# Expert steps of a fused attention and mixture-of-experts layer: all four of a pair of tiles in the next pair's turn

## The chip, the core and the metric

One NeuronCore of a Trainium2 chip. The metric is the device time of one execution in microseconds, the median over several runs. The engines are named as in the profile: PE (TensorE matmuls), PEld (its weight loads), DVE (VectorE), ACT (ScalarE), POOL (GpSimd), SP (SyncE, which issues DMAs).

## What is computed

4096 tokens of 64 channels. First banded self-attention with 4 heads inside rows of 64 tokens, then a layer in which a graph attention over 262,144 random edges decides which two of four experts each token uses:

```python
x = x + attention(_ln_c(x), w_in, b_in, w_out, b_out, band=16)      # rows of 64, 4 heads of 16
t = to_tokens(x)
xn = _ln_t(t)
h = (xn @ W_gat).reshape(M, HEADS, NUM_EXPERTS)                     # router features
...                                                                 # softmax over incoming edges, sum of messages
scores = layernorm(agg).reshape(M, HEADS, NUM_EXPERTS).mean(1)
topk_s, topk_i = top_k(scores, 2); w = softmax(topk_s)
for ei in range(NUM_EXPERTS):
    g = where(topk_i == ei, w, 0.0).sum(-1)
    hh = gelu(xn @ W1[ei] + b1[ei])                                 # 64 -> 128
    out = out + g[..., None] * (hh @ W2[ei] + b2[ei])               # 128 -> 64
t = t + out
```

The expert outputs don't depend on the edges, only their weights g do. The kernel computes all four experts for every token, keeps the outputs in `y_all`, and weights them at the end.

## The kernel before

The work has four stretches. Each engine has one instruction list, written out by hand; semaphores tie the lists together, and each engine takes its own list strictly in order.

**Attention turns with sorting beside them.** The tokens are 32 tiles of 128, taken in 8 *pairs* (turns 0 to 7) of 4 tiles each. In a turn PE computes scores (L857 and L862), transposes the exponentials (L875), multiplies by the values (L883), transposes the attention output (L894), applies the output projection (L899), transposes the next pair's normalized tokens (L830), and makes the next pair's queries, keys and values (L837, L838, L841). DVE subtracts the maxima (L1256, L1257), divides by the sums (L1266, L1269), adds the projection to the residual (L1279, which reads L899's result), makes the second layer norm (L1280 to L1287), adds the value bias (L1237, which reads L841's result), and between all that it sorts the edges: at ten places of each turn, `sort_on()` puts in a share of the sort (L1141, L1142: minimum and maximum). The shares are set when the program is built, so DVE's order is fixed. ACT does the exponentials (L669), copies results out of PSUM (L654, L672, L676, L687), scales keys (L659, L661) and does the experts' gelu (L632). At the end of a turn PE transposes the normalized tokens (L917) and ACT copies them to the token buffer `tT`.

**Expert steps.** A step is one expert for one pair: on PE `first_layer` (L790, two float32 matmuls, which the trace records as four), on ACT the gelu (L632), on PE `second_layer` (L801, four matmuls, eight records; for experts 0 and 2 with a bias row L796 ahead of it). After experts 1 and 3 ACT copies two experts' outputs to `y_all` (L637). On PE the first layer of a step is issued ahead of the second layer of the step before, so that ACT's gelu of the one runs beside PE's second layer of the other. There are 8 x 4 = 32 steps. Turns 1 to 7 hold two steps each: experts 0 and 1 of an even pair in the turn behind it, experts 2 and 3 in the turn after that (L887 to L891 of PE's `pair`, by `k`). The token buffer of even pairs therefore lives for two turns, and `tT` has two halves. The odd pairs' tokens are kept in `tT_late` (L686).

**The late steps.** The other 18 steps come from the list `LATE_STEPS`: four directly behind the turns, one ahead of the merge's first transpose, the others inside and behind the merge, by two tables:

```python
SHARE, OUT_SHARE, BACK_SHARE = (4, 1), (0, 0, 0, 0, 0, 1, 1), (1, 1, 1, 1, 1, 1, 5)
```

**The merge.** The 128 partitions' sorted lists are merged in 7 stages. In each stage PE turns the keys twice ("out" and "back", L957, two transposes of 128x128), ACT and DVE each copy half of the result back to SBUF (ACT L438, L439, L721; DVE L440, L441, L1344), and DVE goes on with minima and maxima. DVE tells PE by `to_turn` (L1358, L1369), PE answers by `turned`. After each transpose PE and ACT have that transpose's share of late steps.

**Edges.** The sorted edges go to DRAM, SP loads them, POOL gathers 136 x 128 node records one column at a time (L604) from 340 to 497 us, and DVE, PE and ACT work on them in 8 groups, with DVE waiting for a group's records in L1486. The first groups also hold a histogram for the last node (DVE L1224, PE L783), for which PE has to have reached L965 behind the merge. Then come the weights, the gated sum over `y_all` (L391 to L394) and the output.

Of the kernel before, what the change touches and what calls it, by code (L numbers as in the profile page):

```python
# [28 lines left out]
P = 128  # L29
# [5 lines left out]
EXPERTS, FF = 4, 128  # L35
# [11 lines left out]
UTOK = UNIT * P  # L47
PAIRS = UNITS // 2
# [56 lines left out]
def build(nc, x, edges, w_in_t, w_out_t, w_gat, w1, w2, b2row, cols, rows, ident, band, iota, out):  # L105
    with ExitStack() as ctx:
        def sb(name, shape, dt=F32):
            return ctx.enter_context(nc.sbuf_tensor(name, shape, dt))
# [68 lines left out]
        tT_late = sb("tT_late", [P, PAIRS // 2, UTOK])  # L177
# [9 lines left out]
        tT = [dense[:, i * UTOK:(i + 1) * UTOK] for i in (3, 4)]  # L187
# [234 lines left out]
        DONE = 2 * (PAIRS - 1)  # L422
        LATE_STEPS = [(PAIRS - 2, e) for e in (2, 3)] + [(u, e) for u in range(1, PAIRS, 2) for e in range(EXPERTS)]
        SHARE, OUT_SHARE, BACK_SHARE = (4, 1), (0, 0, 0, 0, 0, 1, 1), (1, 1, 1, 1, 1, 1, 5)
        assert sum(SHARE) + sum(OUT_SHARE) + sum(BACK_SHARE) == len(LATE_STEPS)
        assert DONE + len(LATE_STEPS) == PAIRS * EXPERTS

# [195 lines left out]
        def _(act):  # L623
# [16 lines left out]
            def late_expert(j):  # L640

                if j < len(LATE_STEPS):
                    gelu(DONE + j, LATE_STEPS[j][1])

            def late_out(j):

                u, e = LATE_STEPS[j]
                if e % 2 == 1:
                    experts_out((DONE + j) // 2, u, e // 2)

# [14 lines left out]
            def pair(i, odd, m, k, more):  # L665

                for c in range(2):
                    act.wait_ge(sc_cen, 2 * i + c + 1)
                    nc.scalar.activation(es[c], s1[c], ACT.Exp, scale=HD ** -0.5).then_inc(e_sb, 1)  # L669
                for c in range(2):  # L670
                    act.wait_ge(eT_ps, 2 * i + c + 1)
                    nc.scalar.copy(eT[c], psE[c]).then_inc(eT_sb, 1)  # L672
                if k is not None:
                    gelu(2 * i - 2, 2 * k)
                act.wait_ge(oT_ps, i + 1)
                nc.scalar.copy(oT, psOT).then_inc(oT_sb, 1)  # L676
                if k is not None:
                    gelu(2 * i - 1, 2 * k + 1)
                if more:
                    tokens(i + 1)  # L680
                    queries_keys(i + 1)
                if k is not None:
                    experts_out(i - 1, 2 * m, k)
                act.wait_ge(tT_ps, i + 1)
                if odd:
                    nc.scalar.copy(tT_late[:, bass.ds(m, 1), :].rearrange("p a n -> p (a n)"), psTT)  # L686
                nc.scalar.copy(tT[odd], psTT).then_inc(tT_sb, 1)  # L687
# [10 lines left out]
            def late_steps(j0, j1):  # L698

                for j in range(j0, j1):  # L700
                    late_expert(j + 1)
                    late_out(j)

            late_expert(0)
            late_steps(0, SHARE[0])
# [3 lines left out]
            def evacuate(log_width):  # L709
                plan, mid, turns, at = merge_plan(log_width), 1 << (log_width - 1), 0, SHARE[0]  # L710
                at = SHARE[0] + SHARE[1]
                late_steps(SHARE[0], at)
                for n in STAGES:
                    turns += 1
                    act.wait_ge(turned, turns)
                    flip(nc.scalar, KEYS[plan[n, True]][:, 0:mid], turned_half(log_width, 0), n).then_inc(evac_act, 2)
                    late_steps(at, at + OUT_SHARE[n - 1])
                    at += OUT_SHARE[n - 1]
# [4 lines left out]
                    late_steps(at, at + BACK_SHARE[n - 1])  # L723
                    at += BACK_SHARE[n - 1]
# [48 lines left out]
        def _(pe):  # L773
# [19 lines left out]
            def second_layer(n, e):  # L793
# [12 lines left out]
            def late_tokens(u):  # L806

                return tT_late[:, u // 2, :] if u % 2 else tT[0]

            def late_first(j):  # L810

                if j < len(LATE_STEPS):
                    u, e = LATE_STEPS[j]
                    first_layer(late_tokens(u), e)

            def late_steps(j0, j1):

                for j in range(j0, j1):
                    n, (u, e) = DONE + j, LATE_STEPS[j]
                    if e % 2 == 0:  # L820
                        pe.wait_ge(ffy_sb, n // 2 + 1)
                    pe.wait_ge(ff_sb, n + 1)
                    late_first(j + 1)
                    second_layer(n, e)
# [20 lines left out]
            def router_features(i, odd):  # L845

                turn_wait(pe, tT_sb, i + 1)
                for t in range(UNIT):
                    mm = nc.tensor.matmul(psH[:, 2 * t:2 * t + 2, :].rearrange("p i c -> p (i c)"),
                                          tT[odd][:, t * P:(t + 1) * P], wgat[:, :], start=True, stop=True)  # L850
                mm.then_inc(h_ps, 1)

            def pair(i, odd, k, more):

                turn_wait(pe, qk_sb, i + 1)
# [12 lines left out]
                if k is not None:  # L868
                    router_features(i - 1, 1 - odd)
                    first_layer(tT[0], 2 * k)  # L870
# [25 lines left out]
                tr.then_inc(oT_ps, 1)  # L896
                turn_wait(pe, oT_sb, i + 1)
# [15 lines left out]
                if k is not None:  # L913
                    turn_wait(pe, h_sb, i)
# [9 lines left out]
            pair(0, 0, None, True)  # L924
            pe.wait_ge(parts_ready, 1)
            with pe.Fori(0, PAIRS // 2 - 1) as m:
                pair(2 * m + 1, 1, 0, True)
                pair(2 * m + 2, 0, 1, True)
            pair(PAIRS - 1, 1, 0, False)
# [6 lines left out]
            router_features(PAIRS - 1, 1)  # L936
            late_first(0)
            late_steps(0, SHARE[0])
# [6 lines left out]
            def turn_keys(log_width):  # L945
                plan, turns, at = merge_plan(log_width), 0, SHARE[0] + SHARE[1]
                late_steps(SHARE[0], at)
                for n in STAGES:
                    for where, share in (("out", OUT_SHARE), ("back", BACK_SHARE)):
# [789 lines left out]
```

## Time and profile before

| | us |
|---|---|
| median of 3 runs | 591.64 |
| lowest, highest | 588.84, 592.56 |
| the profiled execution | 588.55 |
| its span in the trace | 586.7 |

The profiled execution's time is 1.85 us longer than the span of its instructions. It lies 3.1 us below the median. In the span, 40 to 250 us hold the turns 1 to 7, 250 to 336 the steps behind them, the counts and the merge, 336 to 500 the gathers, and the rest the last group and the output. "Idle before" in a row is how long the engine stood still ahead of that instruction, with what ended it. PEclk 0.50 is a granted clock of 1.2 GHz, 1.00 is 2.4 GHz.

### The profile page before, as it was taken

The numbers are of one execution on the slowest core, as the hardware profiler recorded it, in microseconds if no ns is written. First come the engines' busy times: TensorE is split into PE (matmuls) and PEld (weight loads), VectorE is DVE, ScalarE is ACT, GpSimd is POOL, SyncE is SP. The second block draws the span as 40 slices with busy tenths as digits, with TensorE's granted clock in tenths as the row PEclk, the third lists the DMA queues.
The fourth block names the chain that finished last, engine by engine and source line by source line (L and its number), as shares of the span: only waits on it lengthen the run. The fifth ranks groups of instructions, "written<-read, shape, count | busy, mean of one in ns | idle before, by whom it ended". The sixth has DMA issues, their size and how long they took to land.

```text
span 586.7 us, 7361 instructions
## 1 busy us (share of the span) xinstructions
PE 326.3 (56%) x2501; PEld 253.5 (43%) x2502; DVE 466.1 (79%) x1157; ACT 160.6 (27%) x241; POOL 183.5 (31%) x203
## 2 busy tenths in 40 slices
PE   2454756473727475686537777776676558514000
PEld 1323544352525353464325565575666547414000
DVE  2989799979899999877777758988876956773596
ACT  2222423242323333222212213244224404400000
POOL 3250202020202000200000067777777777730300
PEclk9765557565665656555555555576778577676555
DMA  8100000000000000013000021010010101000012
GB/s 225 61 1 1 1 1 1 0 1 0 0 0 1 0 0 0 1 14 20 1 1 1 12 27 9 8 9 9 8 10 9 9 8 9 9 6 2 1 25 48
DMA packets 21471, 8.04 MB, mean 14 GB/s; under 512 B 17493, under 2 KB 21045, under 8 KB 21173
## 3 DMA queue, kind: packets, MB, share of 16 engines
q1 hardware_dynamic: 17077, 6.13, 4.7%
q0 software_dynamic: 4352, 1.40, 2.8%
q8 instruction: 21, 0.34, 0.2%
q14 instruction: 21, 0.17, 0.1%
HBM read 5.75 MB, written 1.77 MB: 13 GB/s over the span
## 4 chain that ended last, share of the span: by engine, by line
DVE 45%; POOL 23%; issue 12%; PE 12%; ACT 4%; DMA 1%; SPq 1%; DVEq 1%; POOLq 0%; ACTq 0%
POOL room L604 21%; DVE room L1141 9%; DVE room L1142 9%; PE ps L993 2%; PE ps L801 2%; PE ps L957 2%; DVE y_all L391 2%; ACT L632 2%; PE ps L790 1%; PE ps L899 1%; DVE dense L1257 1%; PE ps L875 1%; DVE vb L1237 1%; DVE mx_a L1256 1%; DVE th L1287 1%
## 5 line engine op out<-in xcount | busy, mean ns | idle before, releaser
L604 POOL DMA_INDIRECT room<-node_records,idx x136 | 138.0, 1014 | 133.3 <-DMA idx<-sorted_src 92.1
L1141 DVE TENSOR_TENSOR room<-room 128x128 f32<-128x128 f32 (+3 forms) x225 | 93.7, 416 | 5.4
L1142 DVE TENSOR_TENSOR room<-room 128x128 f32<-128x128 f32 (+3 forms) x225 | 93.4, 415 | 0.0
L801 PEld LDWEIGHTS ps<-w_sb,hh 128*128 128x128 f32 x256 | 57.7, 321 | 7.3 <-issue 5.2
L576 POOL TENSOR_SCALAR var<-var 128x4 f32<-128x4 f32 x8 | 2.3, 291 | 184.5 <-DVE var L1284 184.5
L801 PE MATMUL ps<-w_sb,hh 128*128 128x64 f32 x256 | 58.2, 407 | 0.0
L993 PE MATMUL ps<-room,dense 128*128 128x144 f32 x272 | 48.0, 345 | 11.7 <-DVE room L1518 11.7
L875 PE MATMUL ps<-idn,dense 128*128 128x128 f32 x64 | 16.9, 418 | 62.7 <-ACT dense L669 62.7
L993 PEld LDWEIGHTS ps<-room,dense 128*128 128x128 f32 x272 | 45.1, 241 | 12.3 <-DVE room L1518 12.3
L875 PEld LDWEIGHTS ps<-idn,dense 128*128 128x128 f32 x64 | 11.2, 212 | 68.5 <-issue 68.5
L735 ACT CAST dense<-room 128x2176 f32<-128x2176 bf16 x8 | 33.6, 4197 | 0.0
L977 PE MATMUL ps<-idn_b,room 128*128 128x128 bf16 x136 | 16.3, 313 | 29.5 <-DVE room L1445 28.3
L1224 DVE TENSOR_TENSOR ohs_lo_a<-room,iota_b 128x1024 bf16<-128x1024 bf16 x29 | 20.0, 689 | 15.9 <-PE ps L783 10.3
L669 ACT ACTIVATE dense<-dense 128x512 f32<-128x512 f32 x16 | 10.1, 630 | 70.2 <-DVE dense L1257 70.2
L632 ACT ACTIVATE hh<-ps,col 128x512 f32<-128x512 f32 x32 | 22.0, 688 | 24.7 <-PE ps L790 24.6
L977 PEld LDWEIGHTS ps<-idn_b,room 128*128 128x128 bf16 x136 | 14.3, 163 | 30.4 <-DVE room L1445 28.8
L957 PE MATMUL ps<-idn,room 128*128 128x128 f32 x28 | 9.6, 448 | 26.5 <-DVEq L1369 15.2
L783 PE MATMUL ps<-ohs_hi_a,ohs_lo_a 128*128 128x32 bf16 x232 | 19.9, 241 | 7.1 <-DVE ohs_hi_a L1225 7.1
L739 ACT ACTIVATE w_exp<-w_gap 128x48 f32<-128x48 f32 x8 | 1.9, 243 | 79.9 <-DVE w_gap L1536 79.9
L783 PEld LDWEIGHTS ps<-ohs_hi_a,ohs_lo_a 128*128 128x128 bf16 x232 | 17.8, 163 | 10.6 <-DVE ohs_hi_a L1225 10.3
L1518 DVE TENSOR_TENSOR room<-ps,msg 128x2448 f32<-128x2448 f32 x8 | 21.7, 2708 | 0.3
L790 PE MATMUL ps<-tT_late,w_sb 64*128 64x256 f32 x64 | 19.6, 711 | 2.7 <-ACT y_all L637 2.7
(292 smaller groups left out, 707.8 us busy)
## 6 DMA issues: line engine op xcount, KB each, us to landing
room<-node_records,idx POOLq DMA_INDIRECT x136, 2.4
room<-edges SPq DMA_DIRECT2D x2, 1024.0 KB, 7.9
x_sb<-x SPq DMA_DIRECT2D x1, 896.0 KB, 6.2
out<-t_sb SPq DMA_DIRECT2D x2, 352.0 KB, 3.2
node_records<-tab SPq DMA_DIRECT2D x1, 320.0 KB, 7.8
out<-t_sb SPq DMA_DIRECT2D x1, 320.0 KB, 2.9
w_sb<-w SPq DMA_DIRECT2D x1, 256.0 KB, 2.9
win<-w_in_t SPq DMA_DIRECT2D x1, 192.0 KB, 2.6
```

The source lines that it names most:

```text
L604: pool.indirect_dma_start(rec_all[:, g * CH + c, :], None, node_dram, bass.IndirectOffsetOnAxis(idx[:, g, c:c + 1], 0)).then_inc(rec_in[g] ...
L632: nc.scalar.activation(hh[:, e % 2, :, :], psF, ACT.Gelu, bias=col[:, COL_B1 + e:COL_B1 + e + 1]).then_inc(ff_sb, 1)
L735: nc.scalar.copy(oh_lo[g % 2], oh_b[:, :, 0:CH].rearrange("p n c -> p c n")).then_inc(oh_cast, 1)
L783: mm = nc.tensor.matmul(psC, ohs_lo[h][:, :, c], ohs_hi[h][:, :, c], start=False, stop=False, skip_group_check=True)
L790: nc.tensor.matmul(psF[:, c, :], w1_sb[rows_, e * FF:(e + 1) * FF], tokens_[rows_], start=True, stop=True).then_inc(ff_ps, 1)
L801: mm = nc.tensor.matmul(psZ[:, 2 * t + c, e % 2, :], hh[:, e % 2, c, t * P:(t + 1) * P], w2_sb[:, e * C:(e + 1) * C], start=False, stop=Tr ...
L875: tr = nc.tensor.transpose(psE[c][:, a, :], ev[:, a, :], idn[:, :])
L977: tr = nc.tensor.transpose(psX[k][:, c - c0, :], oh_b[:, :, c], idn_b[:, :])
L993: mm = nc.tensor.matmul(psD, oh_lo[g % 2][:, c, :], rhs2[:, c, :, :].rearrange("p a b -> p (a b)"), start=c == 0, stop=c == CH - 1, skip_g ...
L1141: v.tensor_tensor(olo, lo, hi, first).then_inc(sort_step, 1)
L1142: v.tensor_tensor(ohi, lo, hi, second).then_inc(sort_step, 1)
L1518: v.tensor_tensor(rhs2, bcast(psHot, 3, MSG), bcast(msg[:, :, :], 2, WIN), ALU.mult).then_inc(rhs2_done, 1)
```

## The change

Each turn from 1 to 7 computes all four experts of the pair before it: `gelu`, `first_layer` and `second_layer` stand four times in the turn, `experts_out` twice. Only the last pair's four steps are behind the turns; the list of late steps, its tables, `late_expert`, `late_out`, `late_first`, `late_steps` and `tT_late` are gone. One token buffer is enough, and the loop over turns 1 to 6 holds one turn instead of two. The lists of DVE, POOL and SP are the same, instruction by instruction. The diff, cut:

```diff
-        tT_late = sb("tT_late", [P, PAIRS // 2, UTOK])
-        tT = [dense[:, i * UTOK:(i + 1) * UTOK] for i in (3, 4)]
+        tT = dense[:, 3 * UTOK:4 * UTOK]
-        SHARE, OUT_SHARE, BACK_SHARE = (4, 1), (0, 0, 0, 0, 0, 1, 1), (1, 1, 1, 1, 1, 1, 5)
...
 @block.scalar
-            def pair(i, odd, m, k, more):
+            def pair(i, experts, more):
+                n = EXPERTS * (i - 1)
...
-                if k is not None:
-                    gelu(2 * i - 2, 2 * k)
+                if experts:
+                    gelu(n, 0)
+                    gelu(n + 1, 1)
                 act.wait_ge(oT_ps, i + 1)
                 nc.scalar.copy(oT, psOT).then_inc(oT_sb, 1)
-                if k is not None:
-                    gelu(2 * i - 1, 2 * k + 1)
+                if experts:
+                    gelu(n + 2, 2)
+                    experts_out(2 * i - 2, i - 1, 0)
                 if more:
                     tokens(i + 1)
+                if experts:
+                    gelu(n + 3, 3)
+                if more:
                     queries_keys(i + 1)
-                if k is not None:
-                    experts_out(i - 1, 2 * m, k)
+                if experts:
+                    experts_out(2 * i - 1, i - 1, 1)
                 act.wait_ge(tT_ps, i + 1)
-                if odd:
-                    nc.scalar.copy(tT_late[:, bass.ds(m, 1), :].rearrange("p a n -> p (a n)"), psTT)
-                nc.scalar.copy(tT[odd], psTT).then_inc(tT_sb, 1)
+                nc.scalar.copy(tT, psTT).then_inc(tT_sb, 1)
...
-            pair(0, 0, None, None, True)
-            with act.Fori(0, PAIRS // 2 - 1) as m:
-                pair(2 * m + 1, 1, m, 0, True)
-                pair(2 * m + 2, 0, m, 1, True)
-            pair(PAIRS - 1, 1, PAIRS // 2 - 1, 0, False)
+            pair(0, False, True)
+            with act.Fori(0, PAIRS - 2) as m:
+                pair(m + 1, True, True)
+            pair(PAIRS - 1, True, False)
...
 @block.tensor
-                if k is not None:
-                    turn_wait(pe, ffy_sb, i)
-                    turn_wait(pe, ff_sb, 2 * i - 1)
-                    first_layer(tT[0], 2 * k + 1)
-                    second_layer(2 * i - 2, 2 * k)
+                if experts:
+                    turn_wait(pe, ffy_sb, 2 * i - 1)
+                    turn_wait(pe, ff_sb, n + 1)
+                    first_layer(tT, 1)
+                    second_layer(0)
                 turn_wait(pe, o_done, 2 * i + 2)
...
                 tr.then_inc(oT_ps, 1)
+                if experts:
+                    turn_wait(pe, ff_sb, n + 2)
+                    first_layer(tT, 2)
+                    second_layer(1)
                 turn_wait(pe, oT_sb, i + 1)
...
                 mm.then_inc(y_ps, 1)
                 if more:
                     tokens(i + 1)
-                if k is not None:
-                    turn_wait(pe, ff_sb, 2 * i)
-                    if more:
-                        turn_wait(pe, var2_done, i + 1)
-                        projections(i + 1)
-                    second_layer(2 * i - 1, 2 * k + 1)
-                elif more:
+                if experts:
+                    turn_wait(pe, ff_sb, n + 3)
+                    first_layer(tT, 3)
+                    turn_wait(pe, ffy_sb, 2 * i)
+                    second_layer(2)
+                if more:
                     turn_wait(pe, var2_done, i + 1)
                     projections(i + 1)
-                if k is not None:
+                if experts:
+                    turn_wait(pe, ff_sb, n + 4)
+                    second_layer(3)
                     turn_wait(pe, h_sb, i)
...
             def turn_keys(log_width):
...
-                        late_steps(at, at + share[n - 1])
-                        at += share[n - 1]
-                assert at == len(LATE_STEPS)
```

PE's list in a turn, from the second layer of expert 0 (or 2) on. Before (L801 second layer, L894 transposes of the attention output, L899 output projection, L830 next tokens, L837 to L841 next projections, L801 the other second layer):

```order
L801 MATMUL ps<-w_sb,hh 128x64 x4
L894 MATMUL ps<-idn,o_sb 128x128 x2
L899 MATMUL ps<-wout,dense 128x128 x2
L346 REGISTER_ALU
L830 MATMUL ps<-idn,xh 128x128 x2
L837 MATMUL ps<-dense,win 128x256
L838 MATMUL ps<-dense,win 128x256
L841 MATMUL ps<-win,dense 64x64 x8
L801 MATMUL ps<-w_sb,hh 128x64 x4
```

After, at the same place (L777 second layer, L851, L860 and L786 the transposes, the output projection and the next tokens, L766 first layer, L772 bias row):

```order
L777 MATMUL ps<-w_sb,hh 128x64 x4
L851 MATMUL ps<-idn,o_sb 128x128 x2
L345 REGISTER_ALU
L766 MATMUL ps<-dense,w_sb 128x256 x2
L777 MATMUL ps<-w_sb,hh 128x64 x4
L860 MATMUL ps<-wout,dense 128x128 x2
L345 REGISTER_ALU
L786 MATMUL ps<-idn,xh 128x128 x2
L345 REGISTER_ALU
L766 MATMUL ps<-dense,w_sb 128x256 x2
L772 MATMUL ps<-b_rows,ones_b 128x512
L777 MATMUL ps<-w_sb,hh 128x64 x4
```

A first layer and a second layer have moved in between the transposes and the output projection; another such pair, with its bias row, stands behind the next tokens, where the projections followed directly before.

PE's list at the beginning of the merge, before (L957 the transposes of a stage, L790, L796 and L801 late steps):

```order
L445 COMPARE_AND_BRANCH
L790 MATMUL ps<-tT_late,w_sb 128x256 x2
L796 MATMUL ps<-b_rows,ones_b 128x512
L801 MATMUL ps<-w_sb,hh 128x64 x4
L957 MATMUL ps<-idn,room 128x128 x4
L790 MATMUL ps<-tT_late,w_sb 128x256 x2
L801 MATMUL ps<-w_sb,hh 128x64 x4
```

After, for the whole merge (L923 the transposes; the loads read how wide the merge has to be):

```order
L909 TENSOR_LOAD cnt_i
L909 ISA x2
L439 COMPARE_AND_BRANCH
L923 MATMUL ps<-idn,room 128x128 x28
L439 UNCONDITIONAL_BRANCH
```

The 28 transposes of the 14 turnings now follow one another on PE, without late steps among them.

## Rows read from the trace of the kernel before

**Rows 1.** windows: PE, PEld, DVE, ACT, POOL busy us (instructions), PE clock, DMA

```profile
40.00:250.00 210.00, 123.90 (x810) 88.06 (x810) 190.37 (x380) 69.11 (x118) 23.25 (x38) 0.59 0.00 0
250.00:336.00 86.00, 56.55 (x213) 38.38 (x211) 66.33 (x281) 20.02 (x44) 0.00 (x0) 0.50 0.07 6
```

**Rows 2.** DVE's waits, 40 to 250 us: total, times, longest

```profile
DVE t_sb L1279 <- PE ps L899: 7.9, 7, 3.5
```

**Rows 3.** timeline of turn 3: start, us, engine, line, [idle before <-releaser]

```profile
114.40 0.69 ACT L632 ACTIVATE hh<-ps,col 128x512 f32<-128x512 f32 x1
114.63 0.36 DVE L1269 TENSOR_TENSOR o_sb<-ps,sm_b 128x64 f32<-128x64 f32 x2
...
115.23 1.22 PE L790 MATMUL ps<-dense,w_sb 64*128 64x256 f32 x4 [0.89 <-ACT hh L632]
...
116.79 1.81 PE L801 MATMUL ps<-w_sb,hh 128*128 128x64 f32 x8
...
118.39 0.63 PE L894 MATMUL ps<-idn,o_sb 128*128 128x128 f32 x2
119.06 0.37 ACT L676 COPY dense<-ps 128x256 f32<-128x256 f32 x1 [3.97 <-PE ps L894]
...
119.58 1.19 PE L899 MATMUL ps<-wout,dense 128*128 128x128 f32 x4 [0.55 <-ACT dense L676]
...
120.91 0.42 DVE L1279 TENSOR_TENSOR t_sb<-ps,t_sb 128x256 f32<-128x256 f32 x1 [3.51 <-PE ps L899]
...
123.66 1.19 PE L837 MATMUL ps<-dense,win 128*128 128x256 f32 x2 [2.46 <-DVE var L1284]
```

**Rows 4.** PE's waits, 40 to 250 us

```profile
PE ps L899 <- ACT dense L676: 3.9, 7, 0.6
```

**Rows 5.** timeline of the tightest turn, where the projections are used

```profile
216.30 1.12 PE L841 MATMUL ps<-win,dense 128*64 128x64 f32 x16
...
218.67 0.86 DVE L1237 TENSOR_TENSOR vb<-ps,row 64x256 f32<-64x256 f32 x2
...
220.53 1.99 PE L862 MATMUL ps<-dense 64*64 64x256 f32 x16
...
225.42 0.69 DVE L1256 TENSOR_REDUCE mx_a<-ps 128x8 f32<-128x512 f32 x1
```

**Rows 6.** timeline of the merge's last stage

```profile
329.63 0.69 PE L957 MATMUL ps<-idn,room 128*128 128x128 f32 x2 [0.97 <-DVEq L1369]
...
330.25 1.23 PE L790 MATMUL ps<-tT_late,w_sb 64*128 64x256 f32 x4
...
330.35 0.35 DVE L1344 TENSOR_SCALAR room<-ps,col 128x128 f32<-128x128 f32 x1 [0.84 <-PE ps L957]
...
331.40 1.97 PE L801 MATMUL ps<-w_sb,hh 128*128 128x64 f32 x8
```

**Rows 7.** PE's waits, 265 to 336 us

```profile
PE ps L957 <- DVEq L1369: 15.2, 7, 3.9
PE ps L957 <- DVEq L1358: 11.3, 7, 1.8
PE ps L790 <- ACT y_all L637: 1.4, 2, 0.7
```

**Rows 8.** timeline where the count begins

```profile
346.97 0.69 DVE L1224 TENSOR_TENSOR ohs_lo_a<-room,iota_b 128x1024 bf16<-128x1024 bf16 x1 [3.96 <-PEq L967]
```

**Rows 9.** DVE's waits, 336 to 587 us

```profile
DVE zr L1486 <- DMA room<-node_records,idx: 12.3, 3, 4.5
```

**Rows 10.** windows: granted clock (PEclk) in three stretches

```profile
97.00:100.50 3.50, 3.39 (x32) 1.85 (x31) 3.42 (x6) 2.58 (x4) 0.54 (x1) 1.00 0.00 0
114.00:122.00 8.00, 5.75 (x28) 4.13 (x25) 4.19 (x12) 2.41 (x5) 0.00 (x0) 0.50 0.00 0
251.20:268.80 17.60, 16.21 (x63) 11.89 (x63) 13.89 (x42) 4.61 (x7) 0.00 (x0) 0.50 0.32 20
```

**Rows 11.** timeline: a first layer at the higher clock

```profile
99.69 0.70 PE L790 MATMUL ps<-dense,w_sb 64*128 64x256 f32 x4
```

More of the change, by code:

```diff
@@ L420, in build @@
         KEYS = [key_a, key_b]
-        DONE = 2 * (PAIRS - 1)
-        LATE_STEPS = [(PAIRS - 2, e) for e in (2, 3)] + [(u, e) for u in range(1, PAIRS, 2) for e in range(EXPERTS)]
-        SHARE, OUT_SHARE, BACK_SHARE = (4, 1), (0, 0, 0, 0, 0, 1, 1), (1, 1, 1, 1, 1, 1, 5)
-        assert sum(SHARE) + sum(OUT_SHARE) + sum(BACK_SHARE) == len(LATE_STEPS)
-        assert DONE + len(LATE_STEPS) == PAIRS * EXPERTS
         def turned_half(log_width, h):
@@ L638, in experts_out @@
                                psZ.rearrange("p i e c -> p i (e c)")).then_inc(ffy_sb, 1)
[L640 to L649, printed above, removed]
             def tokens(i):
@@ L691, in _ @@
             queries_keys(0)
-            pair(0, 0, None, None, True)
-            with act.Fori(0, PAIRS // 2 - 1) as m:
-                pair(2 * m + 1, 1, m, 0, True)
-                pair(2 * m + 2, 0, m, 1, True)
-            pair(PAIRS - 1, 1, PAIRS // 2 - 1, 0, False)
[L698 to L705, printed above, removed]
+            pair(0, False, True)
+            with act.Fori(0, PAIRS - 2) as m:
+                pair(m + 1, True, True)
+            pair(PAIRS - 1, True, False)
+            for e in range(EXPERTS):
+                gelu((PAIRS - 1) * EXPERTS + e, e)
+                if e > 1:
+                    experts_out((PAIRS - 1) * 2 + e - 2, PAIRS - 1, e - 2)
             act.wait_ge(cnt_done, 1)
@@ L709, in evacuate @@
             def evacuate(log_width):
-                plan, mid, turns, at = merge_plan(log_width), 1 << (log_width - 1), 0, SHARE[0]
-                at = SHARE[0] + SHARE[1]
-                late_steps(SHARE[0], at)
+                plan, mid, turns = merge_plan(log_width), 1 << (log_width - 1), 0
                 for n in STAGES:
@@ L716, in evacuate @@
                     flip(nc.scalar, KEYS[plan[n, True]][:, 0:mid], turned_half(log_width, 0), n).then_inc(evac_act, 2)
-                    late_steps(at, at + OUT_SHARE[n - 1])
-                    at += OUT_SHARE[n - 1]
                     turns += 1
@@ L722, in evacuate @@
                                          scale=col[:, COL_SIGN + n:COL_SIGN + n + 1]).then_inc(evac_act, 1)
-                    late_steps(at, at + BACK_SHARE[n - 1])
-                    at += BACK_SHARE[n - 1]
             by_width(act, widest, evacuate)
@@ L791, in first_layer, with second_layer @@
                                      stop=True).then_inc(ff_ps, 1)
-            def second_layer(n, e):
+            def second_layer(e):
                 if e % 2 == 0:
@@ L804, in second_layer @@
                     mm.then_inc(ffy_ps, 1)
[L806 to L824, printed above, removed]
             def tokens(i):
@@ L843, in projections, with router_features @@
                 mm.then_inc(v_ps, 1)
-            def router_features(i, odd):
+            def router_features(i):
                 turn_wait(pe, tT_sb, i + 1)
@@ L849, in router_features, with pair @@
                     mm = nc.tensor.matmul(psH[:, 2 * t:2 * t + 2, :].rearrange("p i c -> p (i c)"),
-                                          tT[odd][:, t * P:(t + 1) * P], wgat[:, :], start=True, stop=True)
+                                          tT[:, t * P:(t + 1) * P], wgat[:, :], start=True, stop=True)
                 mm.then_inc(h_ps, 1)
-            def pair(i, odd, k, more):
+            def pair(i, experts, more):
+                n = EXPERTS * (i - 1)
                 turn_wait(pe, qk_sb, i + 1)
@@ L867, in pair @@
                             mm.then_inc(sc_ps[c], 1)
-                if k is not None:
-                    router_features(i - 1, 1 - odd)
-                    first_layer(tT[0], 2 * k)
+                if experts:
+                    router_features(i - 1)
+                    first_layer(tT, 0)
                 for c in range(2):
@@ L903, in pair @@
                     tokens(i + 1)
-                if k is not None:
-                    turn_wait(pe, ff_sb, 2 * i)
-                    if more:
-                        turn_wait(pe, var2_done, i + 1)
-                        projections(i + 1)
-                    second_layer(2 * i - 1, 2 * k + 1)
-                elif more:
+                if experts:
[4 more added lines that the diff above has]
+                if more:
                     turn_wait(pe, var2_done, i + 1)
                     projections(i + 1)
-                if k is not None:
+                if experts:
+                    turn_wait(pe, ff_sb, n + 4)
+                    second_layer(3)
                     turn_wait(pe, h_sb, i)
@@ L923, in _ @@
             pe.wait_ge(band_ready, 1)
-            pair(0, 0, None, True)
+            pair(0, False, True)
             pe.wait_ge(parts_ready, 1)
[L926 to L929, printed above, removed]
+            with pe.Fori(0, PAIRS - 2) as m:
+                pair(m + 1, True, True)
+            pair(PAIRS - 1, True, False)
             pe.wait_ge(keys_done, 1)
@@ L935, in _ @@
             tr.then_inc(cnt_ps, 1)
-            router_features(PAIRS - 1, 1)
-            late_first(0)
-            late_steps(0, SHARE[0])
+            router_features(PAIRS - 1)
+            first_layer(tT, 0)
+            for e in range(EXPERTS):
+                if e % 2 == 0:
+                    pe.wait_ge(ffy_sb, (PAIRS - 1) * 2 + e // 2 + 1)
+                pe.wait_ge(ff_sb, (PAIRS - 1) * EXPERTS + e + 1)
+                if e + 1 < EXPERTS:
+                    first_layer(tT, e + 1)
+                second_layer(e)
             pe.wait_ge(h_sb, PAIRS)
@@ L945, in turn_keys @@
             def turn_keys(log_width):
-                plan, turns, at = merge_plan(log_width), 0, SHARE[0] + SHARE[1]
-                late_steps(SHARE[0], at)
+                plan, turns = merge_plan(log_width), 0
                 for n in STAGES:
-                    for where, share in (("out", OUT_SHARE), ("back", BACK_SHARE)):
+                    for where in ("out", "back"):
                         turns += 1
```

## The prediction, on record before the changed kernel ran

> **What bounds the kernel now.** I began with busy time by stretch, because the change moves work from one stretch to another. The attention turns (40 to 250 us) keep DVE busy for 190.37 of 210 us, PE for 123.90; in the stretch with the merge (250 to 336) DVE is busy for 66.33 of 86 and PE for 56.55 [rows 1]. DVE is the busiest engine in both. DVE's own instructions are the same list before and after, so only its waits can change. Next, therefore, what DVE waits for in the turns: the out-projection (L1279 on PE's L899), 7.9 us in 7 waits, one in each turn that computes experts [rows 2].
>
> The timeline of one turn shows why L1279 waits [rows 3]. ACT's gelu starts at 114.40, PE takes a first layer at 115.23 (1.22 us), a second layer with its bias row up to 118.60, the transposes of the attention output (L894) at 118.39, and after ACT's copy the out-projection L899 at 119.58 for 1.19 us. DVE starts L1279 at 120.91 after waiting 3.51 us. DVE gave its part (L1269) by 114.99; PE's queue is late, because an expert step stands in it ahead of L894. So in these turns DVE follows PE at this one point, and whatever is put ahead of L899 moves DVE by its full length. Afterwards PE waits for DVE: 2.46 us ahead of the projections L837 [rows 3].
>
> **The change part by part.** Of the 18 expert steps outside the turns, 14 go into the turns, two more in each of seven (turns 1 to 7); the last pair's 4 stay behind the turns. The order of PE shows where the two land: one first layer with one second layer between L894 and L899, the other pair between L830 and L837.
>
> *Between L894 and L899.* A first layer and a second layer without a bias row, one behind the other, are in the merge: L790 starts at 330.25, L801 ends at 331.40 + 1.97 = 333.37, so 3.12 us, and L790 starts 0.62 us after L957's two transposes, which are like L894's [rows 6]. So L899 would start 0.62 + 3.12 = 3.74 us after L894 instead of 119.58 - 118.39 = 1.19 us [rows 3], that is 2.55 us later. This replaces the wait of L899 for ACT's copy, which exists in each of the seven turns (3.9 us in 7) [rows 4]: the copy of 0.37 us now hides beneath the 3.12. ACT holds nothing up: its added gelu (0.69 us) can run while PE is in the second layer (1.81 us) ahead of L894, as its input is there at 116.45. L1279 already waits in every one of the seven turns, so nothing absorbs the delay: 7 x 2.55 = 17.9 us. The bounds of the step: 2.4 us if the register waits and the records' overlaps fall well, 2.8 us if each of the two new register waits costs about 0.1; 16.8 to 19.6 us for seven.
>
> *Between L830 and L837.* A first layer, a bias row and a second layer took 118.60 - 115.23 = 3.37 us [rows 3]. PE is idle for 2.46 us there, so the projections start 0.91 us later against DVE's clock. Who waits for them: DVE's L1237, and, through ACT, the scores L862. In the tightest turn L841 ends at 217.42 and L1237 starts at 218.67, 1.25 us of cover; the scores end at 222.52 and DVE reads them from 225.42, 2.90 us of cover [rows 5]. Both covers hold, the first with 0.34 us to spare. Cost zero; without the cover it would be a wait of up to 0.91 us in some turns. The fourth step's second layer stands where one stands today, behind the projections. The last turn has no projections; there all of it stands ahead of L917, whose result DVE reads only after more sorting.
>
> *What goes from the merge.* Here a gain would have to come from. But PE reaches each of the 14 transposes early: it waited for DVE at all of them, 15.2 and 11.3 us in 7 and 7 waits, and for nothing but 1.4 us of ACT's besides [rows 7]. DVE's 0.84 us there is the length of two transposes and a signal [rows 6], with no step in front of them. Taking the steps away leaves this as it is: zero. Behind the merge five steps run on, and DVE's first count waits 3.96 us for PE's queue; that goes. But later DVE waits 12.3 us in 3 waits for the gathered records of the last groups [rows 8, 9], so what it gains at 347 us it waits for there. Zero, at most 4.0.
>
> *Small parts.* The copy into the second token buffer leaves ACT (off the path), two ACT copies of expert outputs per turn instead of one stand in idle time of ACT (3.97 us ahead of L676 in [rows 3]), and loops of one turn branch back oftener on PE and ACT; DVE, POOL and SP, whose DMAs and gathers are the same list, have none of it. Zero.
>
> *Sum.* 17.9 us, against the profiled execution: 588.55 + 17.9 = 606.4. The runs' median, 591.64, lies 3.1 above that execution, so by the median it would be 609.5. I take 607.5, between them.
>
> *The clock.* In 114 to 122 us, where the new step goes, PE's granted clock is 0.50, the lower level of 1.2 GHz. It does rise once a turn, around the scores: in 97 to 100.5 us it is 1.00, and a first layer then takes 0.70 us instead of 1.22. But five expert steps one behind another, 251.2 to 268.8 us with PE busy 16.21 of 17.60 us, stay at 0.50 throughout [rows 10, 11]. So more expert steps of the same kind need not raise it, and I price them at the low level. The Trainium skill ("TensorE: Matmul & The Clock Gate", section "What's actually happening") says "the default state is throttled, and activity releases the throttle". By that rule a turn with PE busier could raise the clock, and the sum would be that of the second or third case below; this trace agrees for the scores and disagrees for the expert steps.
>
> **The rivals.**
> *The clock rises in the middle of the turn.* From the added first layer on PE runs at 2.4 GHz. By 0.70 / 1.22 = 0.57, the 3.12 us become 1.78 and L899's 1.19 become 0.68: 0.62 + 1.78 - 1.19 - 0.51 = 0.70 us a turn, 4.9 us, 593.5. If it rises only with the second layer, some 1.2 us a turn, 597. For it: PE has no idle place left in front of L899. Against: the expert steps in [rows 10]. I take 595.
>
> *Not slower: the clock rises already at the turn's first expert step.* From L790 at 115.23 to the end of L899 at 120.77 PE is busy 5.54 - 0.56 = 4.98 us; with 3.12 more and all at 0.57 it is 4.62, so L899 ends 0.92 us earlier than now. Each turn gains that, or its wait at L1279 if that is shorter: at most 7 x 0.92 = 6.4 us, 582.1; I take 583. It decides at a granted clock of 1.00 from L790 on; the seven turns' 0.50 there speak against it.
>
> *A second wait.* The cover of 0.34 us at L1237 is too small, since ACT now does a copy and a gelu more ahead of the queries and keys and PE has more register waits. With 1 us in each of six turns: 606.4 + 6 = 612.5. For it: the narrow cover in the later turns. Against: in the turn of [rows 5] PE's part would have to grow by more than a further half us.
>
> *The end moves with the count.* The 3.96 us come through to the end: 606.4 - 4.0 = 602.5. Against: the three waits for records.
>
> **How the numbers follow.** The forecast 0.68, clock mid-turn 0.13, clock from the start 0.04, second wait 0.09, count 0.06. The forecast's own range is 588.55 + 16.8 = 605.4 to 588.55 + 19.6 + 3.1 = 611.3. Down to 597.5 the range takes in the count and half of the clock's case, up to 612.5 half of the second wait. A measurement of this kernel can tell about 1% from no change (5.9 us). Within 1% are half of the clock's mid-turn case (0.06) and half of the last clock case (0.02): 0.08. Faster by more: the other half of that last case and a remainder for what I have not thought of, 0.03. Slower by more: the rest, 0.89.
>
> **What would show it.** Right: DVE's wait at the out-projection goes from 7.9 us to about 26 in seven waits, each some 2.5 longer; PE's record shows L894, a first layer of 1.22, a second of 1.97 and then L899, with no wait for ACT; the merge, from the first DVE sign instruction to the source list's DMA, is as long as before; the three waits for records grow by the 4 us. Wrong: first layers of 0.70 us ahead of the out-projection (clock); a new wait at L1237 or at the maxima L1256 (second wait); a merge that shortens by more than 1 us (then steps did stand in its way, unseen).

## The result, and the profile of the changed kernel

The changed kernel takes 608.0 us (median of 4 runs, 606.82 to 608.99) against 591.62 us (588.84 to 592.56) of the kernel before: 16.4 us more, a ratio of 1.0278 (95% interval 1.0242 to 1.0315). 607.5 us were predicted, in a range of 597.5 to 612.5.

Lines have moved by about 40: the transposes of the attention output are now L851, the out-projection L860, the projections L793, DVE's residual L1242, first and second layers L766 and L777, the merge's transposes L923.

Busy time by stretch of the changed kernel, turns 1 to 7 first, then the steps behind them and the merge (columns as in [rows 1]):

```profile
40.00:268.00 228.00, 156.33 (x987) 113.39 (x987) 192.28 (x384) 84.17 (x139) 24.45 (x39) 0.62 0.00 0
268.00:354.00 86.00, 21.16 (x75) 13.05 (x75) 65.63 (x280) 8.21 (x27) 0.00 (x0) 0.50 0.07 6
```

The work arrived where it was meant to: PE's busy time in the merge's stretch fell from 56.55 to 21.16 us. But the stretch is 86 us long either way, and DVE is busy in it for 65.63 us where it was 66.33 [rows 1]. The turns grew longer, though DVE's busy time there hardly changed.

DVE's waits in the turns, 40 to 268 us (total, times, longest):

```profile
DVE t_sb L1242 <- PE ps L860: 23.8, 7, 5.8
DVE th L1250 <- POOL rs L571: 4.3, 4, 1.5
```

The wait at the out-projection, 7.9 us in [rows 2], is 23.8 us in the same seven turns: 15.9 us more. None has appeared at the value bias or at the maxima.

Turn 3 of the changed kernel, the turn of [rows 3], as a timeline (start, duration, engine, line, what it does, [idle before <-releaser]):

```profile
121.16 1.22 PE L766 MATMUL ps<-dense,w_sb 64*128 64x256 f32 x4 [0.89 <-ACT hh L626]
...
122.72 1.81 PE L777 MATMUL ps<-w_sb,hh 128*128 128x64 f32 x8
...
124.32 0.64 PE L851 MATMUL ps<-idn,o_sb 128*128 128x128 f32 x2
...
124.88 1.23 PE L766 MATMUL ps<-dense,w_sb 64*128 64x256 f32 x4
124.99 0.37 ACT L661 COPY dense<-ps 128x256 f32<-128x256 f32 x1 [1.87 <-PE ps L851]
126.03 1.78 PEld L777 LDWEIGHTS ps<-w_sb,hh 128*128 128x128 f32 x8 [0.65 <-issue]
126.04 1.97 PE L777 MATMUL ps<-w_sb,hh 128*128 128x64 f32 x8
...
127.80 1.17 PE L860 MATMUL ps<-wout,dense 128*128 128x128 f32 x4
...
129.10 0.42 DVE L1242 TENSOR_TENSOR t_sb<-ps,t_sb 128x256 f32<-128x256 f32 x1 [5.79 <-PE ps L860]
```

From L851 to L860 it is now 127.80 - 124.32 = 3.48 us, where [rows 3] have 1.19. ACT's copy, for which the out-projection needs L851, is done at 124.99 + 0.37 = 125.36; its result lies unused for 2.4 us, because PE's queue still holds a first and a second layer. DVE's wait goes from 3.51 to 5.79 us. In the other turns L860 follows L851 by 3.48 to 3.51 us as well.

PE's and DVE's waits for one another in the merge, 282 to 354 us:

```profile
PE ps L923 <- DVEq L1321: 35.7, 7, 6.8
PE ps L923 <- DVEq L1332: 21.8, 7, 4.6
DVE room L1307 <- PE ps L923: 5.9, 7, 0.8
DVE room L434 <- PE ps L923: 5.9, 7, 0.8
```

Without late steps PE waits longer for DVE: 35.7 us where it was 11.3, and 21.8 where it was 15.2 [rows 7]. DVE's waits for the transposes, 0.84 us at each, are what they were [rows 6]. From DVE's first sign instruction to the cast of the sorted keys the merge runs from 282.43 to

```profile
352.22 0.29 DVE L1344 CAST room<-room 128x256 int32<-128x256 f32 x1
```

(timeline of the changed kernel), which is 69.8 us; before it was 265.20 to 335.06, 69.9 us.

The gathered records, and the last count, from DVE's waits behind the merge, 354 to 606 us:

```profile
DVE zr L1449 <- DMA room<-node_records,idx: 17.5, 5, 4.0
...
DVE cntl L1516 <- PE ps L1005: 5.3, 1, 5.3
```

The 3.96 us that DVE waited for PE's queue at the first count [rows 8] are gone, and the waits for records have grown from 12.3 us in 3 [rows 9] to 17.5 us in 5. The wait at the last count was 3.1 us before; it is 4.7 to 5.7 us in all the other profiles of this study, whatever their change, so it isn't put down to this one. POOL's 136 gathers, the pace of this part, are as long as before:

```profile
L598 POOL DMA_INDIRECT room<-node_records,idx x136: 940/945/2037, 357.4 to 535.7; - x136
```

(one line's instructions: duration ns least/median/most, first and last start). 535.7 - 357.4 = 178.3 us lie between first and last; before, 340.1 to 518.2, 178.1 (the end at 497 us that the description of the kernel before gives is too early).

The two profiled spans, 586.7 and 605.9 us, differ by 19.2 us: 1.4 at the start (L1242 of turn 0 begins at 33.15, before at 31.73), 15.8 in the turns (from that instruction to the same one of turn 7 it is 225.5 us, before 209.7), nothing in the merge, and 2.0 behind the cast. Start and end are not put down to the change: in all seven other profiles of this study that instruction begins at 32.9 to 33.3, and from the start of the last gather to the end of the span it is 70.2 us here, 68.5 before, and 69.0 to 71.2 in the seven. The profiled execution of before was a quick one in these two places, as its 3.1 us below the median said.

### The profile page after: what moved, and what is told of

It is laid out like the page before. It is cut to its first block, busy times and chain, and to the rows that moved or that the text cites. A ratio compares the mean times of both kernels' runs of the same rounds, so it can differ in the third digit from the quotient of the medians.

```text
span 605.9 us, 7437 instructions
## 1 busy us (share of the span) xinstructions
PE 318.4 (53%) x2501; PEld 249.3 (41%) x2502; DVE 465.6 (77%) x1157; ACT 159.7 (26%) x237; POOL 183.7 (30%) x203
## 4 chain that ended last, share of the span: by engine, by line
DVE 43%; POOL 22%; PE 16%; issue 12%; ACT 4%; DMA 1%; SPq 1%; DVEq 1%; POOLq 0%; ACTq 0%
POOL room L598 20%; DVE room L1104 9%; DVE room L1105 9%; PE ps L777 4%; PE ps L766 3%; PE ps L956 2%; PE ps L923 2%; DVE y_all L390 1%; ACT L626 1%; DVE dense L1220 1%; PE ps L832 1%; PE ps L860 1%; DVE vb L1200 1%; DVE mx_a L1219 1%; DVE mx_b L1219 1%
## 5 line engine op out<-in xcount | busy, mean ns | idle before, releaser
L956 PE MATMUL ps<-room,dense 128*128 128x144 f32 x272 | 50.8, 359 | 11.7 <-DVE room L1481 11.7
L777 PEld LDWEIGHTS ps<-w_sb,hh 128*128 128x128 f32 x256 | 54.0, 303 | 7.2 <-issue 5.2
L777 PE MATMUL ps<-w_sb,hh 128*128 128x64 f32 x256 | 54.3, 387 | 0.0
L956 PEld LDWEIGHTS ps<-room,dense 128*128 128x128 f32 x272 | 47.9, 253 | 12.4 <-DVE room L1481 12.4
L923 PE MATMUL ps<-idn,room 128*128 128x128 f32 x28 | 9.6, 448 | 57.5 <-DVEq L1321 35.7
L766 PE MATMUL ps<-dense,w_sb 64*128 64x256 f32 x128 | 35.6, 647 | 7.8 <-ACT hh L626 7.1
L923 PEld LDWEIGHTS ps<-idn,room 128*128 128x128 f32 x28 | 4.0, 203 | 62.9 <-DVEq L1321 38.3
```

The lines of the kernel that those rows point to most:

```text
L766: nc.tensor.matmul(psF[:, c, :], w1_sb[rows_, e * FF:(e + 1) * FF], tokens_[rows_], start=True, stop=True).then_inc(ff_ps, 1)
L923: tr = nc.tensor.transpose(dst[:, q * P:(q + 1) * P], src[:, c0:c0 + P], idn[:, :])
L956: mm = nc.tensor.matmul(psD, oh_lo[g % 2][:, c, :], rhs2[:, c, :, :].rearrange("p a b -> p (a b)"), start=c == 0, stop=c == CH - 1, skip_g ...
```

## The experiments

The theory was: all that is lost lies between L851 and L860, because PE's queue holds two layers there, at the lower clock; the merge gives nothing back. (From here on a *pair* of layers is one first layer with one second layer of an expert, as they stand together in PE's queue.) The rivals: a gain in the merge exists and is offset by a larger loss, or the pair ahead of the projections costs something too. Each ratio is to the kernel before on the same chip.

**The late steps, taken out of the kernel before.** Here the lists of PE and ACT for merge and edges are empty of expert steps, while the turns are unchanged. Fourteen of the 32 expert outputs are left out; POOL writes zeros in their place.

```diff
-        LATE_STEPS = [...]
-        SHARE, OUT_SHARE, BACK_SHARE = (4, 1), (0, 0, 0, 0, 0, 1, 1), (1, 1, 1, 1, 1, 1, 5)
+        LATE_STEPS = ([...])[:4]
+        SHARE, OUT_SHARE, BACK_SHARE = (4, 0), (0,) * 7, (0,) * 7
...
```

> The kernel before without the 14 expert steps inside and behind the merge: experts 2 and 3 of pair 1 and all of pairs 3, 5 and 7 are left out, their outputs are zeros that POOL writes in its idle time. Theory (the steps in the merge cost nothing, so the change had nothing to win there): the same as the kernel before, 591.6 within 2 us, PE's waits for DVE in the merge grow, DVE's waits at the 14 turnings stay 0.84 us each. Rival (steps did hold up the turnings or the copies by ACT): 5 us or more faster, the stretch from the first sign instruction to the keys' cast shorter than 69.9 us by as much.

Measured: 593.0 us (590.3 to 594.18), ratio 1.0006 (0.9988 to 1.0024). The merge's waits in its profile, 265 to 336.5 us:

```profile
DVE room L1346 <- PE ps L959: 5.9, 7, 0.8
DVE room L439 <- PE ps L959: 5.9, 7, 0.8
PE ps L959 <- DVEq L1360: 35.5, 7, 6.5
PE ps L959 <- DVEq L1371: 21.8, 7, 4.6
```

The same as in the changed kernel, within 0.3 us. Fourteen expert steps, some 44 us of PE at 3.12 us each, can be taken from the merge and the stretches beside it; the time doesn't fall by more than 0.7 us, the lower end of the interval. The 4.0 us at the first count go the same way: there, too, the wait is gone and the waits for records are 18.7 us in 5. So there was no gain in this part that the runs can tell from nothing; the first rival falls.

**The pair ahead of the out-projection, left out of the changed kernel.**

```diff
                     turn_wait(pe, ff_sb, n + 2)
-                    first_layer(tT, 2)
-                    second_layer(1)
+                    pe.sem_inc(ff_ps, 2)
+                    pe.sem_inc(ffy_ps, 1)
                 turn_wait(pe, oT_sb, i + 1)
```

> The changed kernel without the first layer of expert 2 and the second layer of expert 1 between the transposes of the attention output and the output projection, in turns 1 to 7; their gelu and copies by ACT stay, on stale data. Theory (the place ahead of the output projection is the whole loss): DVE's wait for the projection goes back from 23.8 to about 8 us, and the time from 608.0 to 592, within 2 us of the kernel before. Rival (the turn is longer because PE or ACT have more to do in it as a whole): the wait shrinks but the time stays above 598.

Measured: 592.07 us (590.85 to 593.72), ratio 1.0004 (0.9985 to 1.0024). Waits of DVE and PE in its turns, 40 to 250 us:

```profile
DVE t_sb L1242 <- PE ps L860: 8.0, 7, 3.5
...
PE ps L860 <- ACT dense L661: 3.9, 7, 0.6
```

Both are back at the values of [rows 2, 4]. All of the loss hangs on these two calls. ACT's gelu and copies of that step still run here, so they are not what costs the time.

**The pair ahead of the projections, left out of the changed kernel.**

```diff
                     turn_wait(pe, ff_sb, n + 3)
-                    first_layer(tT, 3)
+                    pe.sem_inc(ff_ps, 2)
                     turn_wait(pe, ffy_sb, 2 * i)
-                    second_layer(2)
```

> The changed kernel without the other added pair: the first layer of expert 3, the bias row and the second layer of expert 2 between the next tokens and the projections are left out in turns 1 to 7; ACT's part stays. Theory (these fill a place where PE waits for DVE): no change, 608.0 within 2 us, PE's wait for the second norm's variance ahead of the projections comes back with some 2.4 us a turn. Rival (they delay the values or the scores, unseen): 4 us or more faster.

Measured: 606.43 us (605.66 to 607.6), ratio 1.0246 (1.0216 to 1.0276), beside 1.0278 (1.0242 to 1.0315) of the changed kernel; the intervals overlap. Its waits in the turns, DVE's and PE's (40 to 262 us):

```profile
DVE t_sb L1241 <- PE ps L860: 23.8, 7, 5.8
...
PE ps L793 <- DVE var L1246: 14.8, 6, 2.5
```

PE waits for DVE ahead of the projections again (2.5 us at most, like the 2.46 of [rows 3]), and DVE's wait at the out-projection is the changed kernel's 23.8. The medians lie 1.6 us apart, which the runs don't tell from nothing, and the intervals alone would leave room for a few us. The profiles say more: from DVE's residual in turn 0 to that in turn 7 it is 225.6 us here (33.04 to 258.63) and 225.5 in the changed kernel. The pair costs the turns nothing.

**The pair ahead of the out-projection, twice.** The changed kernel with a second copy of the same matmuls, into the same place.

```diff
                     turn_wait(pe, ff_sb, n + 2)
+                    for c, rows_ in enumerate(half_of):
+                        nc.tensor.matmul(psF[:, c, :], w1_sb[rows_, 2 * FF:3 * FF], tT[rows_], start=True, stop=True)
+                    for c in range(2):
+                        for k in range(UNIT):
+                            nc.tensor.matmul(psZ[:, 2 * k + c, 1, :], ...)
                     first_layer(tT, 2)
                     second_layer(1)
```

> The changed kernel with the pair ahead of the output projection issued twice in turns 1 to 7 (two first layers, two second layers; expert 1 is added twice to its output). Theory (each us put there moves DVE by a us, there being no idle time left to fill): the second copy costs its full length, about 3.0 us a turn, more than the first one's 2.3, which filled 0.56 us of waiting: DVE's wait for the projection from 23.8 to about 45 us, the time 608.0 + 21 = 629. Rival (the denser turn raises PE's clock, so the second copy is cheap): less than 12 us more, with first layers of 0.70 us ahead of the projection.

Measured: 628.57 us (626.78 to 629.97), ratio 1.0617 (1.0591 to 1.0643): 20.6 us above the changed kernel, 2.9 a turn. DVE's wait in 40 to 290 us, and PE in turn 3 (L857 and L860 are the copy, L866 is the out-projection):

```profile
DVE t_sb L1248 <- PE ps L866: 45.2, 7, 8.8
```

```profile
130.25 0.64 PE L851 MATMUL ps<-idn,o_sb 128*128 128x128 f32 x2
130.81 1.23 PE L857 MATMUL ps<-dense,w_sb 64*128 64x256 f32 x4
...
131.97 1.97 PE L860 MATMUL ps<-w_sb,hh 128*128 128x64 f32 x8
133.86 1.23 PE L766 MATMUL ps<-dense,w_sb 64*128 64x256 f32 x4
...
135.02 1.97 PE L777 MATMUL ps<-w_sb,hh 128*128 128x64 f32 x8
...
136.78 1.17 PE L866 MATMUL ps<-wout,dense 128*128 128x128 f32 x4
```

A copy takes 133.86 - 130.81 = 3.05 us and the wait grows by (45.2 - 23.8) / 7 = 3.06 us a turn: PE's length goes into DVE's wait one to one. The first pair takes 127.80 - 124.88 = 2.92 us from its start to L860, but cost 2.27, since some 0.6 us of it stand where PE had waited for ACT's copy [rows 4]. Ahead of the out-projection the clock stays at the lower level with twice the work.

**The step that is already there, moved, in the kernel before.** If what stands ahead of L894 or L899 counts in full, the kernel before pays for its own expert step too. Its first layer and second layer go from ahead of the attention output's transposes to behind the next tokens; on ACT the gelu goes behind the copy of the next tokens. Nothing is left out.

```diff
 @block.tensor
-                if k is not None:
-                    turn_wait(pe, ffy_sb, i)
-                    turn_wait(pe, ff_sb, 2 * i - 1)
-                    first_layer(tT[0], 2 * k + 1)
-                    second_layer(2 * i - 2, 2 * k)
                 turn_wait(pe, o_done, 2 * i + 2)
...
                 if more:
                     tokens(i + 1)
+                if k is not None:
+                    turn_wait(pe, ffy_sb, i)
+                    turn_wait(pe, ff_sb, 2 * i - 1)
+                    first_layer(tT[0], 2 * k + 1)
+                    second_layer(2 * i - 2, 2 * k)
```

> The kernel before with one edit: the expert step that stands ahead of the transposes of the attention output (a first layer, a bias row, a second layer) goes behind the next pair's tokens, where PE waits 2.46 us for DVE; ACT copies the tokens ahead of its gelu. Nothing is left out. Theory (whatever stands ahead of the output projection on PE moves DVE): DVE's wait for the projection falls from 7.9 us to 1 to 3, the projections come some 0.9 us later under a cover of 1.25, and the time is 586, 5 to 7 us below the kernel before. Rival (the cover is too thin, the values or the scores become late): a new wait of DVE at the value bias or the maxima, and no gain, 591 or more.

Measured: 583.36 us (583.26 to 583.6), ratio 0.9855 (0.9831 to 0.988); the kernel before has a median of 592.5 on this chip, so 9.1 us are gained, more than expected. Waits of DVE and of PE in 36 to 245 us:

```profile
DVE t_sb L1280 <- PE ps L895: 0.6, 2, 0.3
...
PE ps L890 <- DVE o_sb L1270: 12.0, 7, 4.2
```

DVE's 7.9 us have become 0.6, and now PE waits for DVE ahead of the transposes. 7.3 of the 9.1 us are this wait: from the residual of turn 0 to that of turn 7 it is 202.4 us, before 209.7. The merge is as long as before (69.9 us), so the other 1.8 lie ahead of these turns or behind the merge; where they come from was not settled.

**All four steps in the turn, none ahead of the out-projection.** Two orders of the changed kernel's calls, nothing left out. In the first, one first layer with one second layer stands behind the next tokens, and all others behind the projections; ACT's gelus and copies are put in the matching order:

```diff
 @block.tensor
-                if experts:
-                    turn_wait(pe, ffy_sb, 2 * i - 1)
-                    turn_wait(pe, ff_sb, n + 1)
-                    first_layer(tT, 1)
-                    second_layer(0)
                 turn_wait(pe, o_done, 2 * i + 2)
...
-                if experts:
-                    turn_wait(pe, ff_sb, n + 2)
-                    first_layer(tT, 2)
-                    second_layer(1)
                 turn_wait(pe, oT_sb, i + 1)
...
                 if experts:
+                    turn_wait(pe, ffy_sb, 2 * i - 1)
+                    turn_wait(pe, ff_sb, n + 1)
+                    first_layer(tT, 1)
+                    second_layer(0)
+                if more:
+                    turn_wait(pe, var2_done, i + 1)
+                    projections(i + 1)
+                if experts:
+                    turn_wait(pe, ff_sb, n + 2)
+                    first_layer(tT, 2)
+                    second_layer(1)
...
                     second_layer(2)
-                if more:
-                    turn_wait(pe, var2_done, i + 1)
-                    projections(i + 1)
```

> All four steps stay in the turn, nothing is left out, but none is ahead of the output projection: first layer 1 and second layer 0 stand behind the next tokens, the rest behind the projections. Theory (the place, not the amount of work in the turn, makes the loss): DVE's wait for the projection falls below 3 us and most of the 16 us come back; the scores of the next turn come later by the 6.5 us of two further steps at the low clock, against a cover of 3 to 6 us, so 0 to 3.6 us a turn are given back at the maxima: 586 to 596. Rival (a turn with four steps is too full for PE at any place): 600 or more.

Measured: 595.99 us (593.85 to 597.66), ratio 1.0075 (1.0052 to 1.0097). DVE's waits up to 265 us:

```profile
DVE mx_a L1218 <- PE ps L818: 9.8, 4, 3.4
...
DVE tab L1207 <- PE ps L804: 2.0, 1, 2.0
...
DVE t_sb L1241 <- PE ps L850: 0.6, 2, 0.3
```

The wait at the out-projection is gone, and another has come: behind the projections the steps stand ahead of the next turn's scores, for which DVE's maxima wait. The time is at the upper end of what was expected, and the kernel is slower than before by 0.75%. In the second order one pair stands ahead of the exponentials' transposes, one behind the next tokens, one behind the projections; ACT's list follows, with the first gelu ahead of the exponentials:

```diff
 @block.tensor
                     first_layer(tT, 0)
+                    turn_wait(pe, ffy_sb, 2 * i - 1)
+                    turn_wait(pe, ff_sb, n + 1)
+                    first_layer(tT, 1)
+                    second_layer(0)
                 for c in range(2):
                     turn_wait(pe, e_sb, 2 * i + c + 1)
...
-                    first_layer(tT, 1)
-                    second_layer(0)
                 turn_wait(pe, o_done, 2 * i + 2)
...
-                    first_layer(tT, 2)
-                    second_layer(1)
                 turn_wait(pe, oT_sb, i + 1)
...
                 if experts:
+                    turn_wait(pe, ff_sb, n + 2)
+                    first_layer(tT, 2)
+                    second_layer(1)
+                if more:
+                    turn_wait(pe, var2_done, i + 1)
+                    projections(i + 1)
+                if experts:
                     turn_wait(pe, ff_sb, n + 3)
                     first_layer(tT, 3)
...
 @block.scalar
+                if experts:
+                    gelu(n, 0)
                 for c in range(2):
                     act.wait_ge(sc_cen, 2 * i + c + 1)
...
```

> All four steps stay in the turn, nothing is left out: the first step's gelu comes ahead of the exponentials and its second layer, with the next first layer, ahead of the transposes of the exponentials, where PE waits 57.5 us for ACT in 14 waits; one pair stands behind the next tokens, the rest behind the projections; none ahead of the output projection. Theory: DVE's wait for the projection falls below 3 us, no other wait appears, 583 to 587, faster than both kernels and the same as the moved step in the kernel before. Rival (ACT's change of tables or PE's pair makes the exponentials late): a new wait of DVE at the sums, 590 or more.

Measured: 584.02 us (583.31 to 586.23), ratio 0.987 (0.9848 to 0.9892). Waits in its turns, DVE's up to 265 us and PE's in 36 to 245:

```profile
DVE mx_a L1218 <- PE ps L819: 1.3, 1, 1.3
...
DVE t_sb L1241 <- PE ps L855: 0.6, 2, 0.3
...
PE ps L836 <- ACT dense L655: 25.4, 11, 3.6
```

PE's wait ahead of the exponentials' transposes, 62.1 us in 14 in the changed kernel, has taken the pair in and is 25.4. In five of the seven turns this early pair ran at the higher clock (a first layer of 0.70, a second of 1.00 us), in turns 1 and 6 at the lower (1.22 and 1.81). All four steps fit into a turn at almost no cost to DVE, which waits 0.6 us for the out-projection and once 1.3 for the scores. This order and the kernel before with one step moved (583.36) are both faster than the two kernels compared. They were measured on different chips, and no run tells them apart; from the residual of turn 0 to that of turn 7 both take 202.4 us.

## Why the prediction was right, and where a step missed

*Between L894 and L899.* The mechanism held: one place, seven turns, PE's queue. The size of the term was off. 2.55 us a turn were forecast, 17.9 us for seven, with 2.4 as the lower bound; measured were (23.8 - 7.9) / 7 = 2.27 us, 15.9 in all, below that bound. The step that failed is how the records were put together: I took L790's start 0.62 us behind L957 and the out-projection's start at the recorded end of the second layer, 3.74 us in all. In turn 3 the first layer starts 0.56 us after L851, and L860 starts at 127.80, 0.21 us ahead of the recorded end of L777, 126.04 + 1.97 = 128.01. 0.06 + 0.21 = 0.27, and with 3.48 in place of 3.74 this is the difference. The rows of [rows 3] had it already: L801 at 116.79 runs for 1.81 us, to 118.60, and L894 starts at 118.39. So the distance from start to start was to be taken, not start plus duration. The Trainium skill ("Perfetto Trace Analysis", section "Tensor Engine Instruction (MATMUL, LD_WEIGHTS)") says of TensorE that the end in the profile is estimated from the instruction's size and not observed; these 0.21 us agree with it.

*The base of the sum.* The two misses nearly cancelled; that 607.5 lies only 0.5 us from the result is luck. The sum, 606.4, stood on the profiled execution, which was 3.1 us quick; I added 1.1 of these 3.1. By the median it is 591.62 + 15.9 = 607.5, and 608.0 was measured; by the forecast's own term it would have been 609.5.

*Between L830 and L837.* Cost zero held: no wait at L1200 (the value bias) or at L1219 (the maxima), and the turns are as long without the pair (225.6 us) as with it (225.5).

*The merge and the count.* Both zeros held, by the change's own profile and by the kernel before without its late steps. The 4 us of the count were waited for at the records, in five waits and not in the three that were forecast, as POOL's gathers go on for 178 us from the end of the merge with or without DVE's wait at the count.

*The clock.* It rose neither at the turn's first expert step nor at the added one: first layers ahead of the out-projection take 1.22 and 1.23 us in all seven turns. A window around turn 3's steps of the changed kernel:

```profile
120.00:129.00 9.00, 8.11 (x39) 6.27 (x36) 3.09 (x8) 3.34 (x6) 0.00 (x0) 0.50 0.00 0
```

PE is busy for 8.11 of 9 us at a granted clock of 0.50. In three of the seven turns the level did rise in the second layer ahead of the projections (1.03 to 1.32 us instead of 1.80), but that is behind L860, where no one waits. By the rule of the Trainium skill that was weighed, "activity releases the throttle" ("TensorE: Matmul & The Clock Gate", section "What's actually happening"), more expert steps could have paid for a part of themselves; in these turns the level rose only behind the point that decides.

*The rivals.* Both clocks fall with these rows. A second wait: none, so 612.5 falls. The end moving with the count falls with the records.

## What to carry to other kernels

Work that is free on an engine is not free everywhere in that engine's queue: look for the instruction behind it that another engine already waits for, and put the work where the engine itself waits. Time taken from a stretch where the engine waits for others (here 35 us of PE's busy time in the merge's) gives nothing back. And a wait that a profile already shows, here 7.9 us, is worth an experiment: moving the step that caused it took 7.3 us from the turns and 9.1 from the time.

## What the runs showed of the hardware that was not expected

Two copies of the expert pair in a row left the clock at the lower level: in each of the seven turns of the doubled kernel the two first layers ahead of the out-projection take 1.23 us each, the second layers 1.97. At the higher level the first layer took 0.70 us [rows 11].

The recorded group of one matmul line overlaps the next by about 0.2 us (L777 to L860: 128.01 against 127.80), so that durations of consecutive groups add up to more than the time they take.

Pairs of layers of the same size ran at different levels in different places: ahead of the out-projection at the lower one in all seven turns of the changed kernel (1.23 and 1.97 us), ahead of the exponentials' transposes, in the last experiment, at the higher one in five of seven (0.70 and 1.00 us) and at the lower one in the other two (1.22 and 1.81 us).
